# Small experts' gather in row groups of 32 tokens, with rows written in one run and read 512 bytes apart

## The diff under test

The picks are kept in float32. Each token tile is no longer multiplied with a spread matrix; instead four matmuls, one for each group of 32 tokens, use 32 partitions of `xn` and of `pick` each, in plain float32 and in the order tile, then group, so that consecutive matmuls lie in different rows of the array. The results of one group over 4 tiles fill one PSUM bank; there are two sets of four banks. `rows` has its order turned round (group, then expert), with the groups renumbered by `group_at` so that a bank is written in one run of 512 values. ScalarE copies the banks of two groups and VectorE those of the other two. The first layer now reads its moving operand with 512 bytes between neighbouring columns, and writes one bank for each of the 8 sets. GpSimd, `spread` and the high and low parts are gone. The loop over chunks is unrolled, normalised tokens have four buffers and are made ahead for the next chunk during the first layer, and the ReLU is split into 8 parts.

```diff
--- before.py
+++ after.py
@@ -589,7 +589,7 @@
         k.pick_t = cx.enter_context(nc.sbuf_tensor("pick_t", [ES, TOK], F32))
         k.inner = cx.enter_context(nc.sbuf_tensor("inner", [P, ES // 4, TOK // GRP], F32))
         with ExitStack() as first:
-            k.pick = first.enter_context(nc.sbuf_tensor("pick", [P, NT, ES], BF16))
+            k.pick = first.enter_context(nc.sbuf_tensor("pick", [P, NT, ES], F32))
             k.mean = first.enter_context(nc.sbuf_tensor("pick_mean", [P, NT], F32))
             k.rstd = first.enter_context(nc.sbuf_tensor("pick_rstd", [P, NT], F32))
             groups_choose(nc, k, a)
@@ -605,117 +605,98 @@
 WB = 4
 
 
+def group_at(t, g):
+
+    return GPT * TPB * (t // TPB) + TPB * g + t % TPB
+
+
 def groups_inner(nc, k, a):
 
 
 
-    QUADS, BANKS, SB = ES // 4, 4, 5
-    by_pool = lambda t: t % 3 < 2
+    QUADS, BANKS, NX = ES // 4, GPT, 4
     with ExitStack() as cx:
         sb = lambda n, s, d=F32: cx.enter_context(nc.sbuf_tensor("f_" + n, s, d))
         ps = lambda n, s: cx.enter_context(nc.psum_tensor("f_" + n, s, F32))
         sem = lambda n: nc.alloc_semaphore("f_" + n)
-        rows = sb("rows", [P, ES, N])
+        rows = sb("rows", [P, N, ES])
         w = sb("w", [P, WB, NPS, F])
-
-        xn, spread = sb("xn", [P, 2, TPB, P]), sb("spread", [P, SB, GPT, ES], F32R)
-        xn_h, xn_l = sb("xn_h", [P, 2, TPB, P], F32R), sb("xn_l", [P, 2, TPB, P], F32R)
-        own = sb("own", [P, GPT])
+        xn = sb("xn", [P, NX, TPB, P])
         b1_n, b1 = sb("b1_n", [QUADS, P]), sb("b1", [P, QUADS])
-        p_a = ps("p_a", [P, BANKS, 512])
-        p_w = ps("p_w", [P, 2, 512])
+        p_a = ps("p_a", [P, 2 * BANKS, 512])
         s_b, s_b1t, s_b1, s_in, s_w = sem("bias"), sem("b1_t"), sem("b1"), sem("inner"), [sem("w%d" % n) for n in range(WB)]
-        s_xn, s_hi, s_lo = sem("xn"), sem("xn_high"), sem("xn_low")
-        s_g, s_ge, s_own = sem("gathered"), sem("gathered_copied"), sem("own")
-        s_spread = [sem("spread_dve"), sem("spread_pool")]
-        s_w1, s_w1e, s_relu = sem("first"), sem("first_added"), sem("relu")
+        s_xn, s_w1, s_w1e, s_relu = sem("xn"), sem("first"), sem("first_added"), sem("relu")
+        s_g, s_ge = [sem("gathered_%d" % q) for q in range(BANKS)], [sem("gathered_copied_%d" % q) for q in range(BANKS)]
         block = cx.enter_context(nc.Block())
 
         @block.sync
         def _(sp):
             sp.dma_start(b1_n[:], a["L0_ffn_b1"].rearrange("(a q) f -> a (q f)", q=4)).then_inc(s_b, 16)
-            with sp.Fori(0, DC) as c:
+            for c in range(DC):
                 for j in range(SETS):
-                    sp.wait_ge(s_w1, SETS * c + (j - WB + 1 if j >= WB else 0))
-                    sp.dma_start(w[:, j % WB], a["L0_ffn_W1"][NPS * j:NPS * (j + 1), bass.ds(c * P, P), :]
+                    if SETS * c + j >= WB:
+                        sp.wait_ge(s_w1, SETS * c + j - WB + 1)
+                    sp.dma_start(w[:, j % WB], a["L0_ffn_W1"][NPS * j:NPS * (j + 1), c * P:(c + 1) * P, :]
                                  .rearrange("e p f -> p e f")).then_inc(s_w[j % WB], 16)
 
-        def spread_picks(eng, c, t):
...
-                        spread_picks(g, c, t)
+        def gathered(eng, c, b, q):
+
+            eng.wait_ge(s_g[q], B * c + b + 1)
+            at = group_at(TPB * b, q)
+            return rows[:, at:at + TPB, :], p_a[:, BANKS * (b % 2) + q, :].rearrange("p (t e) -> p t e", t=TPB)
 
         @block.scalar
         def _(act):
             act.wait_ge(s_b1t, 1)
             nc.scalar.activation(b1[:], p_a[:, 0, 0:QUADS], ACT.Copy).then_inc(s_b1, 1)
-            with act.Fori(0, DC) as c:
...
-            nc.scalar.activation(k.inner[:], k.inner[:], ACT.Relu).then_inc(s_relu, 1)
+            for c in range(DC):
+                if c:
+                    act.wait_ge(s_w1, SETS * c)
+                for b in range(B):
+                    for q in (0, 1):
+                        to, src = gathered(act, c, b, q)
+                        nc.scalar.activation(to, src, ACT.Copy).then_inc(s_ge[q], 1)
+            for j in range(SETS):
+                act.wait_ge(s_w1e, SETS * (DC - 1) + j + 1)
+                part = k.inner[:, QPS * j:QPS * (j + 1), :]
+                nc.scalar.activation(part, part, ACT.Relu).then_inc(s_relu, 1)
 
         @block.vector
         def _(v):
+            def normalise(c, b):
+                if B * c + b >= NX:
+                    for q in range(BANKS):
+                        v.wait_ge(s_g[q], B * c + b - NX + 1)
+                for t in range(TPB):
+                    tile = TPB * b + t
+                    last = nc.vector.tensor_scalar(xn[:, b % NX, t, :], k.x[:, tile, c * P:(c + 1) * P], k.mean[:, tile:tile + 1],
+                                                   k.rstd[:, tile:tile + 1], ALU.subtract, ALU.mult)
+                last.then_inc(s_xn, 1)
+
+            normalise(0, 0)
             v.wait_ge(s_b1, 1)
             nc.vector.tensor_copy(k.inner[:], b1[:].unsqueeze(2).broadcast_to([P, QUADS, N])).then_inc(s_in, 1)
-            v.wait_ge(s_in, 1)
...
-                normalise(c, 0)
+            for b in range(1, NX):
+                normalise(0, b)
+            for c in range(DC):
+                if c:
+                    v.wait_ge(s_w1, SETS * c)
                 for b in range(B):
-                    if b + 1 < B:
...
-                            spread_picks(v, c, t)
+                    for q in (2, 3):
+                        to, src = gathered(v, c, b, q)
+                        nc.vector.tensor_copy(to, src).then_inc(s_ge[q], 1)
+                    if b + NX < B:
+                        normalise(c, b + NX)
+                if c == 0:
+                    v.wait_ge(s_in, 1)
                 for j in range(SETS):
+                    if c + 1 < DC and j < NX:
+                        normalise(c + 1, j)
                     v.wait_ge(s_w1, SETS * c + j + 1)
                     part = k.inner[:, QPS * j:QPS * (j + 1), :].rearrange("p a n -> p (a n)")
-                    nc.vector.tensor_tensor(part, part, p_w[:, j % 2, :], ALU.add).then_inc(s_w1e, 1)
-            v.wait_ge(s_relu, 1)
+                    nc.vector.tensor_tensor(part, part, p_a[:, j, :], ALU.add).then_inc(s_w1e, 1)
+                v.wait_ge(s_w1e, SETS * (c + 1))
+            v.wait_ge(s_relu, SETS)
 
         @block.tensor
         def _(pe):
@@ -723,24 +704,28 @@
             pe.wait_ge(s_b, 16)
             nc.tensor.transpose(p_a[:, 0, 0:QUADS], b1_n[:], k.ident[0:QUADS, 0:QUADS]).then_inc(s_b1t, 1)
             pe.wait_ge(s_b1, 1)
-            with pe.Fori(0, DC) as c:
...
-                pe.wait_ge(s_ge, NT * c + NT)
+            for c in range(DC):
+                for b in range(B):
+                    pe.wait_ge(s_xn, B * c + b + 1)
+                    if b >= 2:
+                        for q in range(BANKS):
+                            pe.wait_ge(s_ge[q], B * c + b - 1)
+                    elif c:
+                        pe.wait_ge(s_w1e, SETS * (c - 1) + BANKS * (b + 1))
+                    for t in range(TPB):
+                        for q in range(BANKS):
+                            r = slice(GRP * q, GRP * q + GRP)
+                            last = mm(p_a[:, BANKS * (b % 2) + q, t * ES:(t + 1) * ES],
+                                      xn[r, b % NX, t, :], k.pick[r, TPB * b + t, :], start=True, stop=True)
+                            if t == TPB - 1:
+                                last.then_inc(s_g[q], 1)
+                for q in range(BANKS):
+                    pe.wait_ge(s_ge[q], B * c + B)
                 for j in range(SETS):
                     pe.wait_ge(s_w[j % WB], 16 * (SETS // WB * c + j // WB + 1))
-                    pe.wait_ge(s_w1e, SETS * c + (j - 1 if j >= 2 else 0))
                     for e in range(NPS):
                         r = slice(F * (e % 4), F * (e % 4) + F)
-                        last = mm(p_w[r, j % 2, e // 4 * N:(e // 4 + 1) * N], w[:, j % WB, e, :], rows[:, NPS * j + e, :],
+                        last = mm(p_a[r, j, e // 4 * N:(e // 4 + 1) * N], w[:, j % WB, e, :], rows[:, :, NPS * j + e],
                                   start=True, stop=True)
                     last.then_inc(s_w1, 1)
 
@@ -854,7 +839,7 @@
                 def turn(t):
                     pe.wait_ge(s_rte, NT * c + (t - 1 if t >= 2 else 0))
                     for g in range(GPT):
-                        last = nc.tensor.transpose(p_a[:, t % 2, g * P:(g + 1) * P], rows[:, :, GPT * t + g], k.ident[:])
+                        last = nc.tensor.transpose(p_a[:, t % 2, g * P:(g + 1) * P], rows[:, :, group_at(t, g)], k.ident[:])
                     last.then_inc(s_rt, 1)
 
                 turn(0)
```

More of the change, by code:

```diff
@@ L683, in _ @@
-            act.wait_ge(s_w1e, SETS * DC)
-            nc.scalar.activation(k.inner[:], k.inner[:], ACT.Relu).then_inc(s_relu, 1)
+            for c in range(DC):
[9 more added lines that the diff above has]
```

(9 more changed lines are left out.)

## The computation

```python
grouped = x.reshape(b, s // g, g, d)                       # g = 32 tokens
logits = jnp.einsum('bntd,des->bntes', grouped, Wc) + bc
logits = logits + tie
perm = (logits == jnp.max(logits, axis=-3, keepdims=True)).astype(x.dtype)
permuted = jnp.einsum('bntd,bntes->bnesd', grouped, perm)  # the gather
inner = jax.nn.relu(jnp.einsum('bnesd,esdf->bnesf', permuted, W1) + b1)   # the first layer
result_permuted = jnp.einsum('bnesf,esdf->bnesd', inner, W2) + b2
result = jnp.einsum('bnesd,bntes->bntd', result_permuted, perm)
```

## Where the time went without the edit

| what | value |
|---|---|
| time, median of 3 | 3354.23 us (3342.21 to 3356.31) |
| the profiled execution's own time | 3355.86 us |
| its span | 3353.8 us |
| TensorE busy, whole span | 2915.7 us (87%) |
| `groups_inner` in the trace | 498.0 to about 707 us |
| in 498 to 706 us: TensorE / VectorE / ScalarE / GpSimd busy | 133.31 / 151.79 / 135.66 / 105.65 us |
| in 498 to 706 us: mean granted TensorE clock | 0.79 |

### Its profile

The page is one execution under the profiler, slowest core; times in us unless marked ns, Lnnn a source line. Parts: engine busy times, 40 slices in busy tenths (PEclk is TensorE's granted clock), DMA queues, the critical chain, the costliest instruction groups (busy, mean ns, idle before and its releaser), DMA issues. The chain is left out here.

```text
span 3353.8 us, 47416 instructions
## 1 busy us (share of the span) xinstructions
PE 2915.7 (87%) x16200; PEld 2411.1 (72%) x16200; DVE 1791.1 (53%) x3204; ACT 904.7 (27%) x1507; POOL 838.2 (25%) x945
## 2 busy tenths in 40 slices
PE   6999866679989976499999999999999999999930
PEld 5777634568875643489889788798897887988920
DVE  4555478746663746654544534545545345355339
ACT  2333227663332222121222212212222122122100
POOL 1111025410002321413223223232242222232125
PEclk9999897789998878799999999999999999999965
DMA  4000001331111115222322312323213223132145
GB/s 155 2 3 3 1 10 31 50 54 26 25 28 34 56 58 200 75 75 44 80 59 49 89 35 59 87 35 79 66 43 94 42 48 98 24 83 57 17 128 188
DMA packets 288149, 200.40 MB, mean 60 GB/s; under 512 B 154624, under 2 KB 222064, under 8 KB 287984
## 3 DMA queue, kind: packets, MB, share of 16 engines
q1 hardware_dynamic: 260592, 145.92, 15.4%
q0 software_dynamic: 21760, 41.97, 7.3%
q10 hardware_dynamic: 5632, 10.28, 0.9%
HBM read 143.04 MB, written 55.05 MB: 59 GB/s over the span
## 5 line engine op out<-in xcount | busy, mean ns | idle before, releaser
L1768 PE MATMUL e_p_h<-e_rows_h,e_w_h 128*128 128x384 f32 (+1 forms) x1536 | 545.5, 355 | 27.9 <-DVE e_rows_l L1682 27.9
L1692 DVE CAST e_hid_h<-e_hid 128x384 fp32r<-128x384 f32 (+1 forms) x384 | 149.3, 389 | 761.7 <-PE e_p_y L1787 560.7
L1770 PE MATMUL e_p_h<-e_rows_h,e_w_l 128*128 128x384 f32 (+1 forms) x1536 | 545.5, 355 | 0.0
L1769 PE MATMUL e_p_h<-e_rows_l,e_w_h 128*128 128x384 f32 (+1 forms) x1536 | 544.2, 354 | 0.0
L1785 PE MATMUL e_p_y<-e_w_h,e_hid_h 128*128 128x512 f32 x1280 | 503.3, 393 | 22.3 <-DVE e_hid_l L1694 22.1
L1787 PE MATMUL e_p_y<-e_w_h,e_hid_l 128*128 128x512 f32 x1280 | 505.6, 395 | 0.0
L1786 PE MATMUL e_p_y<-e_w_l,e_hid_h 128*128 128x512 f32 x1280 | 505.4, 395 | 0.0
L1566 POOL TENSOR_TENSOR e_pool_gap<-ones 128x1 f32<-128x1 f32 x184 | 49.0, 268 | 1237.9 <-DVE e_y L1710 829.4
L1571 POOL DMA_INDIRECT e_got<-normed_rows,e_index x320 | 321.4, 1004 | 89.9 <-issue 85.9
L1768 PEld LDWEIGHTS e_p_h<-e_rows_h,e_w_h 128*128 128x128 f32 x1536 | 289.5, 188 | 60.4 <-issue 28.7
L1769 PEld LDWEIGHTS e_p_h<-e_rows_l,e_w_h 128*128 128x128 f32 x1536 | 289.1, 188 | 31.2
(11 more groups left out here) (301 smaller groups left out, 4408.2 us busy)
## 6 DMA issues: line engine op xcount, KB each, us to landing
e_w_raw<-in_L_ffn_fc_w SPq DMA_DIRECT2D x512, 64.0 KB, 1.9
e_w_raw<-in_L_ffn_fc_w SPq DMA_DIRECT2D x128, 256.0 KB
x_resident<-in_x SPq DMA_DIRECT2D x8, 1024.0 KB
f_w<-in_L_ffn_W SPq DMA_DIRECT2D x32, 256.0 KB, 3.4
s_w<-in_L_ffn_W SPq DMA_DIRECT2D x32, 256.0 KB, 3.8
x_rows<-x_resident SPq DMA_DIRECT2D x8, 1024.0 KB, 4.3
normed_rows<-r_xn SPq DMA_DIRECT2D x8, 1024.0 KB, 4.4
sum_rows<-r_xn SPq DMA_DIRECT2D x8, 1024.0 KB, 6.6
```

What stands on the lines that cost most here:

```text
L1692: nc.vector.tensor_copy(hid_h[:, bank, 0:w], hid[:, 0:w]).then_inc(s_hh, 1)
L1768: mm(o, hi, rows_h[:, b, cols], start=b == 0, stop=False)
L1769: mm(o, hi, rows_l[:, b, cols], start=False, stop=False)
L1770: last = mm(o, lo, rows_h[:, b, cols], start=False, stop=b == DC - 1)
```

## Measured

The kernel now needs 1.6% less time.

The changed kernel takes 3300.78 us (median of 4, 3291.28 to 3304.56) against 3354.18 us before: a ratio of 0.9838, 95% interval 0.9815 to 0.9862, 53 us faster. The span of the profiled execution went from 3353.8 to 3298.5 us.

A forecast was written before the change was run, and what follows sets the result against it. ScalarE's copies set the gather's pace before; after, VectorE would end last unless TensorE's weight loads serialise. Savings of 52 plus some 14, 66 together, less 12 for first layers, net about 54 us: 3300 us, range 3265 to 3335.

The forecast's parts named there:

- four gathers: Gather of each chunk: expected 22 us, between the VectorE and no-overlap figures, saving 13 us per chunk, 52 in all.
- three restarts between chunks: Between chunks: normalising ahead saves about 3 us at each of three restarts.
- the start and the ReLU at the end: Start of the part and split ReLU: together some 5 us more saved.
- four first layers: First layer of each chunk: strided moving operand and lower clock may add 3 us each, 12 in all.
- The bound by VectorE: Gather: VectorE ends last at 16 to 20 us, from 11 us of copies plus 4.5 to 9 of normalising.
- The bound for no overlap: Gather on TensorE: if weight loads go one after another, 128 times 213 ns is 27 us per chunk.
- The slower case: No row-group overlap, clock at 1.2 GHz: gather 55 us, first layer 19, about 3450 us; chance of slower 0.06.

## Looking back

### Why the prediction came out right, and where its terms did not

The forecast was 3300 us, by a net saving of 54 us; the kernel took 3300.78, 53 less than before. The total was right by luck: two errors of 20 and 29 us in its terms, in opposite directions, nearly cancelled.

**What made the kernel faster.** The gather of tokens took 35 us in each of four feature chunks, because one engine, ScalarE, copied 32 results of 1.1 us each, with 512 bytes between written values. After the change two engines copy, in one run: 0.6 us on ScalarE and 0.68 on VectorE, 16 copies each. The four gathers take 19.6, 17.1, 15.7 and 15.7 us, from the first matmul of a gather to the first of its first layer, and save 72 us together. Writing in one run gave 17 of these 72: with the old layout put back, so that each copy took 1.02 to 1.05 us again, a gather behind the first still took only 20.4 us, and the kernel was faster yet, at 3276 us against 3301. What remains is the sharing of the copies together with what made room for it. One engine alone would need 32 x 1.05 = 34 us for them in that layout, so sharing was needed. VectorE, busy for 28 of the 35 us before, could take its half because the matmuls in row groups need neither the spread-out matrix of picks nor the low parts, both of which VectorE had helped to make. No run has the one without the other, so how the 54 us that were left of the 72 divide between them is not shown.

The account of the part, in us, read from the two traces (the rest of the program gave the other 1 to 3 us, within the spread of the runs):

| term | predicted | measured |
|---|---|---|
| four gathers | -52 | -72 |
| three restarts between chunks | -9 | -11 (3.65 each, now none) |
| the start and the ReLU at the end | -5 | -10 (7.1 and 2.9) |
| four first layers | +12 | +41 |
| sum | -54 | -52 |

**The gather, 22 us predicted, 17 measured.** The bound by VectorE (16 to 20 us) was the right one: 16 copies of 0.68 us and four normalising steps of 1.1 us are 15.3 us, and the gathers took 15.7 to 19.6. (That bound priced a normalising instruction at 563 ns as if at most; 563 is the mean over instructions from 331 to 1131 ns.) I took 22 because TensorE's weight loads might go one after another. They did not set the pace: 16 matmuls in four row groups took 1.17 us at the full clock, some 9 us for 128, and TensorE waited for VectorE's copies. The bound for no overlap, 27 us from 213 ns a matmul, was itself wrong. It came from four transposes of 128 partitions that take 0.85 us and load their weights 512 bytes apart (254 ns a load, the median). Four transposes of the same size whose operand lies in one run take 0.60 us in the trace of the kernel before (141 ns a load):

```profile
719.38 0.60 PE L832 MATMUL s_p_a<-ident,s_w 128*128 128x128 f32 x4
```

So the 213 ns may themselves have held a price for reads 512 bytes apart, the term that the sum then put too low; no run changed that distance alone. With the loop order changed so that nothing overlaps, 128 of these 32-partition matmuls took 18.3 us at a granted clock of 1.00, 143 ns each. Side by side the four row groups, with 128 columns, are 2.29 / 1.17 = 2.0 times as fast.

**The first layer, 3 us more predicted, 10 measured.** This is the term that failed. It went from about 11 us to 20.8 to 21.9. I took the distant read as a small charge hidden behind waits for weight transfers. In fact a set of 16 matmuls went from 1.08 us to 2.3 and more (2.6 to 2.7 on average), TensorE was busy without a break for the whole layer, and the transfers were hidden instead. The granted clock was 1.00 in the layers from 521 and from 634 us, so the clock is not the cause. With the read alone put back in one run the four layers took 41 us instead of 85 and the kernel 3264 us, 36 less; with the distant read alone in the kernel before it took 3412 us, 57 more. The charge is that of the read, in either kernel.

**The slower case.** The way to some 3450 us asked for row groups that do not overlap and a clock that stays at half of full speed. The row groups overlap (1.17 us for 16 matmuls against 2.29 in turn). The granted clock was 0.50 until about 514 us in the first gather and 1.00 in the layer behind it. It fell again for a while in each later gather, where TensorE pauses for the copies (mean granted clock 0.79 in the second, 0.89 in the third and fourth), but the copies set the pace there; the one run in which the first gather was wholly at 0.50 and without overlap lost 15 us there and still took 3328 us, faster than before.

**Restarts, start and end.** The direction was right and the size low, 14 us predicted and 21 measured. Normalising for the next chunk beside the first layer removed the 3.65 us gap between chunks, although the reads of TensorE slowed that work (a mean of 523 ns an instruction against 343 with the read in one run). At the start of the part the wait for the first tokens fell from 7.4 to 0.3 us, and at its end TensorE's pause before the next part from 9.3 to 6.4 us.

### What to carry to other kernels

When a layout is turned so that a copy writes in one run, price the reader too: here 32 copies a chunk were cheap to leave scattered once two engines shared them, while the matmuls that read the result paid more than twice what the copies had gained (44 us against 17 over the four chunks, in the traces). Share the evictions first, and change the layout only if the engine that reads has slack. If a matmul must read its moving float32 operand with gaps, keep the distance off 128, 256 and 512 bytes, which took 18.9, 20.2 and 20.8 to 21.9 us a layer here: by the layers at 496 and 508 bytes (15.1 us against 21.3) I estimate 25 us saved for four, with rows a little longer than 512 bytes. That would be about 3276 us, no better than the old layout with shared copies; that padded kernel was not run, and no distance above 512 bytes was tried.

### What the runs showed of the hardware

- **A moving operand with gaps.** In one run (4 bytes) a set of 16 float32 matmuls of 128 columns, four column groups side by side, takes 1.08 us alone and 0.93 where four sets follow one another without a wait (3.70 us); at 8 bytes 1.16 alone; at 16, 32, 64, 496 and 508 bytes 1.9 (15.0 to 15.2 us for eight), twice the 0.93; at 128 bytes 2.4, at 256 bytes 2.5, at 512 bytes 2.6 to 2.7 on average. So the time steps up between 8 and 16 bytes, stays level to 64, and is higher again at 128, 256 and 512 but not at 496 and 508. What causes either step is not shown.
- **TensorE's reads slow other engines, and it is slowed itself.** Beside reads 512 bytes apart a sum on VectorE took up to 3.9 us instead of 0.69, four normalising instructions up to 3.9 us instead of 1.1, and a part of the ReLU on ScalarE up to 1.9 us instead of 0.63. Two sets in the kernel before with the distant read took 6.96 us beside sums of 3.5 us each. In the changed kernel GpSimd was busy for 0.00 us in all four first layers, so it had no part in the slowing there. The slowing lies there in the first part of each layer: from about the fifth set on a set takes 2.3 to 2.5 us and a sum 0.69 again. Beside reads 256 bytes apart a sum took up to 1.67 us; beside 128, 496 and 508 bytes sums stayed at 0.69 us and normalising instructions at 0.34 to 0.35. Why the engines slow each other is not shown. Why the first sets of a layer were the slowest (3.6 to 3.7 us) stays open. They are slow without other traffic too: in the last layer VectorE, ScalarE, GpSimd and the DMA engines stood still beside most of the first set, as this window of the changed kernel shows (stretch, length, busy us of PE, PEld, DVE, ACT, POOL, granted clock, DMA share, GB/s):

```profile
634.80:635.80 1.00, 1.00 (x16) 0.95 (x12) 0.00 (x0) 0.00 (x0) 0.00 (x0) 1.00 0.00 0
```

- **Scattered writes from PSUM** cost time on both copying engines: 1054 ns against 596 on ScalarE and 1021 against 681 on VectorE, for 128 x 512 float32 with 512 bytes between written values.
